# Five of sixteen LayerNorm tiles: mean and variance by accumulating passes on ScalarE

## The chip, the cores and the metric

The kernel runs on one core of a Trainium2 chip. The core has a matrix engine (TensorE, PE in the profile), a vector engine (VectorE, DVE), an activation engine (ScalarE, ACT), a general engine (GpSimd, POOL) and a queue engine that starts copies (SyncE, SP). Each runs its own list of instructions in order and waits for the others through semaphores. The metric is the device time of one execution in microseconds (us); several executions are timed and the median is taken.

## The reference, cut to what matters

The program is a two-layer decoder on X of 2048 tokens by 512 features. Six sublayers are each followed by a LayerNorm without learned weights:

```
x = layernorm(x + attention(x))
x = layernorm(x + long_convolution(ctx, ctx, x))
x = layernorm(x + ternary_linear(x))
x = layernorm(x + gated_delta_rule(x))
x = layernorm(x + decayed_scan(x, ctx))
x = layernorm(x + ternary_mlp(x))

def layernorm(x, eps=1e-05):
    m = mean(x, over the 512 features)
    v = var(x, over the 512 features)
    return (x - m) / sqrt(v + eps)
```

The first of the six norms is done inside the attention stage. The other five are calls of one function, `norm_stage`, and the change is in that function.

## The kernel before, in words

X stays in SBUF for the whole program as 16 tiles of 128 tokens by 512 features in float32. The stages run one after the other, and each ends in a barrier of all engines, so nothing of the next stage starts before the last engine has finished the norm. There is no scheduler: every stage writes out, for each engine, the list of its instructions and the semaphores that they wait for.

`norm_stage` is called five times: norm1 (ahead of the ternary linear layer), norm2 (ahead of the delta rule, which takes most of the program), norm3 (ahead of the decayed scan), norm4 (ahead of the MLP) and norm5 (ahead of the final store). Its plan:

- DVE computes a six-number statistic of each of the 16 tiles (L143, `norm_st`), reduces each to mean and variance (L146, `norm_mv`) and adds the epsilon (L159, `norm_var`, all 16 tiles in one small instruction).
- ACT, which at the start only loads its activation table (L184), takes the logarithm (L186) and the exponential of minus half of it (L188): a first value of 1/sqrt.
- DVE refines that by one Newton step (L162 to L166) and forms the shift `norm_nb` (L176).
- The result is applied by both engines side by side: ACT takes tiles 0 to 6 (L191), DVE tiles 7 to 15 (L179).

norm4 alone is called with `guarded=True`. There DVE first takes the largest absolute value of each tile's rows (L128), forms its reciprocal (L133, `norm_iM`), multiplies all 16 tiles by it (L139) and only then takes the statistics; four small instructions more (L150 to L156) put the guard and the scaling back into the variance.

Copies for a later stage are begun ahead of three of the norms by SP (L83): the weight of the linear layer, the context of the scan, and the two weights of the MLP.

Of the kernel before, what the change touches and what calls it, by code (L numbers as in the profile page):

```python
# [9 lines left out]
ALU = mybir.AluOpType  # L10
ACT = mybir.ActivationFunctionType
# [3 lines left out]
P = 128  # L15
B, S, D = 8, 256, 512
TOK = B * S
NT = TOK // P
# [23 lines left out]
class Parts:  # L42
# [12 lines left out]
    def sb(self, name, shape, dt=F32):  # L55
        return self.ctx.enter_context(self.nc.sbuf_tensor(f"{self.stage}_{name}", shape, dt))
# [45 lines left out]


BY_ACT = 7


def norm_stage(nc, X, name, guarded=False, square=None):

    with ExitStack() as ctx:  # L111
        pt = Parts(nc, name, ctx)
        sb = pt.sb
        st, mv = sb("st", [P, NT, 6]), sb("mv", [P, NT, 2])
        var, rs, t = sb("var", [P, NT]), sb("rs", [P, NT]), sb("t", [P, NT])
        nb = sb("nb", [P, NT])
        M, iM, ov = sb("M", [P, NT]), sb("iM", [P, NT]), sb("ov", [P, NT])
        mxs, gd, sca = pt.counter("max"), pt.counter("guard"), pt.counter("scaled")
        shift = pt.counter("shift")
        stats, mom, ve_, tab, newton, out = (pt.counter(n) for n in ("stats", "mom", "var", "tab", "newton", "out"))  # L120
        block = ctx.enter_context(nc.Block())

        @block.vector
        def _(dve):
            ve = nc.vector
            if guarded:
                for i in range(NT):
                    ve.tensor_reduce(M[:, i:i + 1], X[:, i, :], AX.X, ALU.max, apply_absolute_value=True)\  # L128
                        .then_inc(mxs.sem, 1)
                dve.wait_ge(mxs.sem, mxs.at(NT))  # L130
                ve.tensor_scalar(M[:, :], M[:, :], 1e-10, None, ALU.max).then_inc(gd.sem, 1)
                dve.wait_ge(gd.sem, gd.at(1))
                ve.reciprocal(iM[:, :], M[:, :]).then_inc(gd.sem, 1)  # L133

                ve.tensor_scalar(ov[:, :], M[:, :], 2.0 ** -64, 1e15, ALU.mult, ALU.min).then_inc(gd.sem, 1)
                dve.wait_ge(gd.sem, gd.at(3))
                ve.tensor_tensor(ov[:, :], ov[:, :], ov[:, :], ALU.mult).then_inc(gd.sem, 1)
                for i in range(NT):
                    ve.tensor_scalar(X[:, i, :], X[:, i, :], iM[:, i:i + 1], None, ALU.mult).then_inc(sca.sem, 1)  # L139
            for i in range(NT):  # L140
                if guarded:
                    dve.wait_ge(sca.sem, sca.at(i + 1))
                ve.bn_stats(st[:, i, :], X[:, i, :]).then_inc(stats.sem, 1)  # L143
            for i in range(NT):
                dve.wait_ge(stats.sem, stats.at(i + 1))
                ve.bn_aggr(mv[:, i, :], st[:, i, :]).then_inc(mom.sem, 1)  # L146
            dve.wait_ge(mom.sem, mom.at(NT))
            if guarded:
                dve.wait_ge(gd.sem, gd.at(4))
                ve.tensor_tensor(ov[:, :], ov[:, :], mv[:, :, 1], ALU.mult).then_inc(gd.sem, 1)  # L150
                dve.wait_ge(gd.sem, gd.at(5))
                ve.tensor_scalar(ov[:, :], ov[:, :], float(D), 1.0, ALU.mult, ALU.is_lt).then_inc(gd.sem, 1)

                ve.tensor_tensor(iM[:, :], iM[:, :], iM[:, :], ALU.mult).then_inc(gd.sem, 1)
                dve.wait_ge(gd.sem, gd.at(7))
                ve.scalar_tensor_tensor(var[:, :], iM[:, :], 1e-5, mv[:, :, 1], ALU.mult, ALU.add)\  # L156
                    .then_inc(ve_.sem, 1)
            else:
                ve.tensor_scalar(var[:, :], mv[:, :, 1], 1e-5, None, ALU.add).then_inc(ve_.sem, 1)  # L159

            dve.wait_ge(tab.sem, tab.at(2))
            ve.tensor_tensor(t[:, :], rs[:, :], rs[:, :], ALU.mult).then_inc(newton.sem, 1)  # L162
            dve.wait_ge(newton.sem, newton.at(1))
            ve.scalar_tensor_tensor(t[:, :], t[:, :], -0.5, var[:, :], ALU.mult, ALU.mult).then_inc(newton.sem, 1)  # L164
            dve.wait_ge(newton.sem, newton.at(2))
            ve.scalar_tensor_tensor(rs[:, :], t[:, :], 1.5, rs[:, :], ALU.add, ALU.mult).then_inc(newton.sem, 1)  # L166
            dve.wait_ge(newton.sem, newton.at(3))
            if guarded:
                ve.tensor_tensor(rs[:, :], rs[:, :], ov[:, :], ALU.mult).then_inc(newton.sem, 1)
                dve.wait_ge(newton.sem, newton.at(4))  # L170
            if square is not None:

                ve.tensor_tensor(t[:, :], rs[:, :], rs[:, :], ALU.mult).then_inc(newton.sem, 1)
                dve.wait_ge(newton.sem, newton.at(4))
                ve.tensor_tensor(square[:, :], t[:, :], mv[:, :, 1], ALU.mult).then_inc(newton.sem, 1)
            ve.scalar_tensor_tensor(nb[:, :], mv[:, :, 0], -1.0, rs[:, :], ALU.mult, ALU.mult)\  # L176
                .then_inc(shift.sem, 1)
            for i in range(BY_ACT, NT):
                ve.tensor_scalar(X[:, i, :], X[:, i, :], mv[:, i, 0:1], rs[:, i:i + 1], ALU.subtract, ALU.mult)\  # L179
                    .then_inc(out.sem, 1)  # L180

        @block.scalar
        def _(act):
            nc.scalar.preload_act_table_set("natural_log_exp_and_others")  # L184
            act.wait_ge(ve_.sem, ve_.at(1))
            nc.scalar.activation(t[:, :], var[:, :], ACT.Ln).then_inc(tab.sem, 1)  # L186
            act.wait_ge(tab.sem, tab.at(1))
            nc.scalar.activation(rs[:, :], t[:, :], ACT.Exp, scale=-0.5).then_inc(tab.sem, 1)  # L188
            act.wait_ge(shift.sem, shift.at(1))
            for i in range(BY_ACT):  # L190
                nc.scalar.activation(X[:, i, :], X[:, i, :], ACT.Identity, bias=nb[:, i:i + 1],  # L191
                                     scale=rs[:, i:i + 1]).then_inc(out.sem, 1)
# [2369 lines left out]
def decoder(nc, a, out):  # L2562
# [3 lines left out]
    with ExitStack() as ctx:  # L2566
        X = ctx.enter_context(nc.sbuf_tensor("X", [P, NT, D], F32))
        consts = make_consts(nc, ctx)
        with ExitStack() as nxt:
            ahead = Ahead(nc, "conv", nxt, [("C", [P, KC, B * CH * HW], a["ctx_rev"])], begun=False)  # L2570
            attn_stage(nc, X, consts, ahead, a["x"].rearrange("b (h p) d -> p (b h) d", p=P), a["xT"], a["WqT"],
                       a["WkT"], a["WvT"], a["WoT"])
            conv_stage(nc, X, consts, ahead, a["filters"], a["dskip"], filters)
        with ExitStack() as nxt:
            ahead = Ahead(nc, "ffn0", nxt, [("W", [P, KC, D], a["W0"])])
            square = nxt.enter_context(nc.sbuf_tensor("square", [P, NT], F32))
            norm_stage(nc, X, "norm1", square=square)
            ffn0_stage(nc, X, consts, ahead, a["gamma"], square)
        norm_stage(nc, X, "norm2")
        delta_stage(nc, X, consts, a["Wba"], a["dt_bias"], a["A_log"], a["Wqkv"], a["Wz"], a["Wout"], a["conv_w"],  # L2580
                    a["norm_w"], g_rows)
        with ExitStack() as nxt:
            ahead = Ahead(nc, "decay", nxt, [("C", [P, KC, TOK], a["ctxT"])])
            norm_stage(nc, X, "norm3")
            decay_stage(nc, X, consts, ahead, a["decay"])
        with ExitStack() as nxt:
            ff = a["W1"].shape[2]
            ahead = Ahead(nc, "ffn1", nxt, [("W1", [P, KC, ff], a["W1"]), ("W2", [P, ff // P, D], a["W2"])])
            norm_stage(nc, X, "norm4", guarded=True)
            ffn1_stage(nc, X, consts, ahead)  # L2590
        norm_stage(nc, X, "norm5")
        store_stage(nc, X, out)
# [61 lines left out]
```

## Time and profile before

| what | value |
|---|---|
| median of 3 runs | 3533.2 us (3532.31 to 3538.77) |
| the profiled execution | 3529.42 us, its span 3527.7 us |
| PE busy | 88% of the span |
| DVE busy | 75% |
| ACT busy | 60% |
| POOL busy | 43% |

The span is what the profiler saw from the first to the last instruction of the core; the profiled execution's own time is 1.7 us longer. The shares are means over the whole program; in the five norms PE does nothing at all, so what a norm takes has to be read from the rows of the norm itself.

### The profile page before, as it was taken

The page shows a single profiled execution, that of the slowest core. Times are in us where ns is not written, and L with a number is a line of the kernel's source. Part 1 is how long each engine was busy: PE and PEld are TensorE (multiplying, and loading weights), DVE is VectorE, ACT ScalarE, POOL GpSimd, SP SyncE. Part 2 cuts the span into 40 slices and gives each one's busy share as a digit, 9 for nine tenths or more (in the row PEclk, how much of TensorE's full clock was granted, in tenths as well). Part 3 has the DMA queues.
Part 4 walks back from the last instruction along what each step waited for, and adds up shares of the span by engine and source line. Part 5 has one row for each costly group of instructions (what it writes and reads, how often), then busy time and mean ns, then how long its engine had stood idle before and what let it go on. Part 6 is the DMA issues. An engine that isn't in the chain of part 4 may idle for free. (4 is left out here: it accounts for less than half of the span.)

```text
span 3527.7 us, 82159 instructions
## 1 busy us (share of the span) xinstructions
PE 3090.6 (88%) x29280; PEld 2170.7 (62%) x29280; DVE 2636.8 (75%) x4740; ACT 2127.8 (60%) x5446; POOL 1516.7 (43%) x1853
## 2 busy tenths in 40 slices
PE   6999788347999999999999999999999999983285
PEld 4666565235777676776767767677676777762142
DVE  3444389874888877888778887788877888776875
ACT  4444410135777777777777777777777777763553
POOL 1111177224555454555545555455554555530000
PEclk9999999778999999999999999999999999996698
DMA  4000011001101011010110101101011010101101
GB/s 191 13 13 1 9 39 42 24 21 46 37 20 38 20 34 42 20 38 20 38 38 20 38 20 42 34 20 38 20 44 33 20 37 20 44 8 63 80 1 48
DMA packets 43229, 120.67 MB, mean 34 GB/s; under 512 B 5824, under 2 KB 10048, under 8 KB 39488
## 3 DMA queue, kind: packets, MB, share of 16 engines
q1 hardware_dynamic: 42816, 115.30, 10.6%
q8 instruction: 242, 3.96, 0.5%
q14 instruction: 171, 1.40, 0.1%
HBM read 110.75 MB, written 4.54 MB: 33 GB/s over the span
## 5 line engine op out<-in xcount | busy, mean ns | idle before, releaser
L2020 DVE TENSOR_TENSOR delta_Pb<-delta_bank,delta_lev 128x512 f16<-128x512 f32 x448 | 311.2, 695 | 196.1 <-PE delta_bank L2350 194.6
L1590 POOL TENSOR_SCALAR_AFFINE_SELECT delta_LA<-delta_LA 128x512 f32<-128x512 f32 x128 | 81.2, 635 | 807.0 <-DVE delta_LA L2049 797.6
L2012 DVE SCALAR_TENSOR_TENSOR delta_F<-delta_bank,delta_cw,delta_F 128x510 f32<-128x510 f32 (+1 forms) x512 | 381.2, 745 | 62.4 <-ACT delta_far L1828 50.1
L2324 PE MATMUL delta_bank<-delta_xh,delta_qkvh 128*128 128x512 f16 x1024 | 390.6, 381 | 4.6 <-DVE delta_qkvl L1985 3.1
L2324 PE MATMUL delta_bank<-delta_xl,delta_qkvh 128*128 128x512 f16 x1024 | 390.4, 381 | 0.0
L2324 PE MATMUL delta_bank<-delta_xh,delta_qkvl 128*128 128x512 f16 x1024 | 390.3, 381 | 0.0
L1610 POOL TENSOR_TENSOR delta_F<-delta_F,delta_far 128x506 f32<-128x506 f32 x256 | 277.6, 1084 | 207.0 <-DVE delta_F L2012 207.0
L1822 ACT ACTIVATE delta_F<-delta_bank,delta_cw 128x512 f32<-128x512 f32 x256 | 178.1, 696 | 270.5 <-PE delta_bank L2324 270.2
L2037 DVE CAST delta_XT<-delta_bank 128x512 f16<-128x512 f32 x384 | 263.2, 686 | 78.0 <-PE delta_bank L2369 77.3
L2309 PE MATMUL delta_bank<-delta_zh,delta_xh 128*128 128x256 f16 x1024 | 279.0, 272 | 0.6 <-ACT delta_gz L1850 0.6
L2309 PE MATMUL delta_bank<-delta_zl,delta_xh 128*128 128x256 f16 x1024 | 278.8, 272 | 0.0
L2309 PE MATMUL delta_bank<-delta_zh,delta_xl 128*128 128x256 f16 x1024 | 278.8, 272 | 0.0
L1787 ACT ACTIVATE delta_Xi<-delta_bank 128x512 f16<-128x512 f32 x320 | 189.8, 593 | 147.0 <-PE delta_bank L2365 146.9
L296 POOL TENSOR_TENSOR attn_dg<-ident,attn_ri 128x1024 f32<-128x1024 f32 x32 | 60.6, 1895 | 340.2 <-DVE attn_ri L519 340.2
L2318 PE MATMUL delta_bank<-delta_oh,delta_ch 128*128 128x512 f16 x512 | 195.1, 381 | 8.6 <-DVE X L2151 7.1
L745 PE MATMUL conv_bank<-conv_kv,conv_T 128*128 128x288 f32 x640 | 172.5, 420 | 30.8 <-POOL conv_kv L703 28.8
L2318 PE MATMUL delta_bank<-delta_ol,delta_ch 128*128 128x512 f16 x512 | 194.6, 380 | 0.0
L2318 PE MATMUL delta_bank<-delta_oh,delta_cl 128*128 128x512 f16 x512 | 194.4, 380 | 0.0
L2049 DVE SCALAR_TENSOR_TENSOR delta_LA<-delta_bank,delta_rk,delta_EL 128x512 f32<-128x512 f32 x256 | 179.4, 742 | 7.2 <-ACT delta_EL L1736 4.8
L1837 ACT ACTIVATE delta_F<-delta_F 128x512 f32<-128x512 f32 x256 | 163.5, 639 | 33.2 <-POOL delta_F L1610 28.8
L2151 DVE SCALAR_TENSOR_TENSOR X<-delta_bank,X 128x512 f32<-128x512 f32 x256 | 173.6, 683 | 12.7 <-PE delta_bank L2318 8.1
L1828 ACT ACTIVATE delta_far<-delta_bank,delta_cw 128x512 f32<-128x512 f32 x256 | 176.6, 690 | 0.0
(352 smaller groups left out, 9302.3 us busy)
## 6 DMA issues: line engine op xcount, KB each, us to landing
delta_Gb<-g_rows SPq DMA_DIRECT2D x66, 512.0 KB, 5.4
delta_st_qkv<-in_Wqkv SPq DMA_DIRECT2D x17, 1024.0 KB, 8.7
conv_T<-filters SPq DMA_DIRECT2D x32, 256.0 KB, 3.1
delta_st_zo<-in_Wz SPq DMA_DIRECT2D x16, 512.0 KB, 9.3
delta_st_zo<-in_Wout SPq DMA_DIRECT2D x16, 512.0 KB, 6.4
ffn_ahead_W<-in_W SPq DMA_DIRECT2D x2, 4096.0 KB, 16.7
conv_ahead_C<-in_ctx_rev SPq DMA_DIRECT2D x1, 6144.0 KB, 26.5
attn_xt<-in_xT SPq DMA_DIRECT2D x8, 512.0 KB, 4.2
```

Source lines behind the costliest of these rows:

```text
L1610: gp.tensor_tensor(dst[:, :, 3:256], dst[:, :, 3:256], src[:, :, 0:253], ALU.add)\
L1787: sc.activation(left(Xi[:, :, :], lvl), comp(bank[5], lvl), ACT.Copy).then_inc(g["xc"].sem, 1)
L1822: sc.activation(F[:, i, :], bank[AT[job] % 2][:, :], ACT.Copy, scale=cw_tap(i, 3))\
L1828: sc.activation(far[:, i % 2, :], bank[AT[job] % 2][:, :], ACT.Copy, scale=cw_tap(i, 0))\
L2012: ve.scalar_tensor_tensor(dst, src, cw_tap(i, 3 - lag), dst, ALU.mult, ALU.add)\
L2020: ve.tensor_tensor(left(Pb[:, lvl, :, :], lvl), comp(bank[5], lvl), bc(lev[:, lvl, :].rearrange("p (n s) -> p n s", s=1 << lvl), 1, 8), AL ...
L2037: ve.tensor_copy(right(XT[:, it.u(off) % 2, :, :], lvl), comp(bank[7], lvl))\
L2049: ve.scalar_tensor_tensor(LA[:, it.u(1) % 2, q, :, 0:256], bank[(6, 2)[b_]][:, :].rearrange("p (a i) -> p a i", a=2), rk2[:, 2 * b_:2 * b_ ...
L2151: ve.scalar_tensor_tensor(X[:, tile, :], bank[AT[f"w{t}"] % 2][:, :], CS, X[:, tile, :], ALU.mult, ALU.add).then_inc(g["wadd"].sem, 1)
L2309: ins = te.matmul(bk[:, sub * 256:(sub + 1) * 256], xx[:, kc, tok:tok + P], ww[:, kc, :], start=(r == 0), stop=(r == 11))
L2318: ins = te.matmul(bk[:, :], cc[:, blk, :], ww[:, v_, :], start=(m == 0), stop=(m == 5))
L2324: ins = te.matmul(bk[:, :], ww[:, QKV[job], kc, :], xx[:, kc, tok:tok + 512], start=(m == 0), stop=(m == 11))
```

## The change

DVE's statistics of tiles 0 to 4 go away (`STATS_BY_ACT = 5`), and with them, in norm4, DVE's scaling of these tiles. ACT does instead, after its table load:

- in norm4 alone, the scaling of the five tiles (a copy with a per-partition scale), once `norm_iM` is there;
- five passes of the function Identity over a tile, with the sum over the features accumulated;
- one small instruction that turns the five sums into minus the means;
- five passes of Square with minus the mean as bias, with the sum of squares accumulated.

The passes write their elementwise result to a scratch tile that nothing reads. DVE, after its own eleven tiles, waits for the last of ACT's squares, moves the five means and variances to their places in `norm_mv` in two small instructions, and goes on as before.

```diff
+STATS_BY_ACT = 5
...
-                for i in range(NT):
+                for i in range(SA, NT):
                     ve.tensor_scalar(X[:, i, :], X[:, i, :], iM[:, i:i + 1], None, ALU.mult).then_inc(sca.sem, 1)
-            for i in range(NT):
+            for i in range(SA, NT):
                 if guarded:
-                    dve.wait_ge(sca.sem, sca.at(i + 1))
+                    dve.wait_ge(sca.sem, sca.at(i + 1 - SA))
                 ve.bn_stats(st[:, i, :], X[:, i, :]).then_inc(stats.sem, 1)
-            for i in range(NT):
-                dve.wait_ge(stats.sem, stats.at(i + 1))
+            for i in range(SA, NT):
+                dve.wait_ge(stats.sem, stats.at(i + 1 - SA))
                 ve.bn_aggr(mv[:, i, :], st[:, i, :]).then_inc(mom.sem, 1)
-            dve.wait_ge(mom.sem, mom.at(NT))
+            dve.wait_ge(squares.sem, squares.at(SA + 1))
+            ve.tensor_scalar(mv[:, 0:SA, 0], sm[:, 1, :], -1.0, None, ALU.mult).then_inc(moved.sem, 1)
+            ve.tensor_scalar(mv[:, 0:SA, 1], sm[:, 2, :], 1.0 / D, None, ALU.mult).then_inc(moved.sem, 1)
+            dve.wait_ge(mom.sem, mom.at(NT - SA))
+            dve.wait_ge(moved.sem, moved.at(2))
...
             nc.scalar.preload_act_table_set("natural_log_exp_and_others")
+            if guarded:
+                act.wait_ge(gd.sem, gd.at(2))
+                for i in range(SA):
+                    nc.scalar.activation(X[:, i, :], X[:, i, :], ACT.Copy, scale=iM[:, i:i + 1]).then_inc(sact.sem, 1)
+
+            for i in range(SA):
+                if guarded:
+                    act.wait_ge(sact.sem, sact.at(i + 1))
+                nc.scalar.activation(junk[:, i, :], X[:, i, :], ACT.Identity, accum_out=sm[:, 0, i:i + 1])\
+                    .then_inc(sums.sem, 1)
+            act.wait_ge(sums.sem, sums.at(SA))
+            nc.scalar.activation(sm[:, 1, :], sm[:, 0, :], ACT.Copy, scale=-1.0 / D).then_inc(squares.sem, 1)
+            act.wait_ge(squares.sem, squares.at(1))
+            for i in range(SA):
+                nc.scalar.activation(junk[:, i, :], X[:, i, :], ACT.Square, bias=sm[:, 1, i:i + 1],
+                                     accum_out=sm[:, 2, i:i + 1]).then_inc(squares.sem, 1)
             act.wait_ge(ve_.sem, ve_.at(1))
```

How the instructions stand on the engines is shown at three places. First ACT's list in norm1; norm2, norm3 and norm5 read alike. Before:

```order
L182 UNCONDITIONAL_BRANCH
L184 ACT_TABLE_LOAD
L186 ACTIVATE norm_t<-norm_var 128x16
L188 ACTIVATE norm_rs<-norm_t 128x16
L191 ACTIVATE X<-X,norm_nb,norm_rs 128x512 x7
```

And in the changed kernel, whose line numbers are larger; `norm_junk` is the scratch tile and `norm_sums` holds sums, means and sums of squares:

```order
L192 ACT_TABLE_LOAD
L201 ACTIVATE norm_junk,norm_sums<-X 128x512 x5
L204 ACTIVATE norm_sums<-norm_sums 128x5
L207 ACTIVATE norm_junk,norm_sums<-X,norm_sums 128x512 x5
L210 ACTIVATE norm_t<-norm_var 128x16
L212 ACTIVATE norm_rs<-norm_t 128x16
L215 ACTIVATE X<-X,norm_nb,norm_rs 128x512 x7
```

Between the table load and the logarithm stand eleven instructions more, each accumulating one with a read of the accumulator behind it that this list folds in; no second table load has come.

Second, DVE's list in norm1, from the statistics to the first step that needs ACT. Before:

```order
L143 BN_STATS norm_st<-X 128x6 x16
L146 BN_AGGR norm_mv<-norm_st 128x2 x16
L159 TENSOR_SCALAR norm_var<-norm_mv 128x16
L162 TENSOR_TENSOR norm_t<-norm_rs 128x16
L164 SCALAR_TENSOR_TENSOR norm_t<-norm_t,norm_var 128x16
```

And now:

```order
L147 BN_STATS norm_st<-X 128x6 x11
L150 BN_AGGR norm_mv<-norm_st 128x2 x11
L152 TENSOR_SCALAR norm_mv<-norm_sums 128x5
L153 TENSOR_SCALAR norm_mv<-norm_sums 128x5
L167 TENSOR_SCALAR norm_var<-norm_mv 128x16
L170 TENSOR_TENSOR norm_t<-norm_rs 128x16
```

Five of each kind have left, and two small moves that wait for ACT stand ahead of the variance.

Third, norm4, where ACT's list has one row more than in norm1, the scaling of its tiles (`norm_iM` is the reciprocal of the largest absolute value). ACT in norm4 now:

```order
L192 ACT_TABLE_LOAD
L196 ACTIVATE X<-X,norm_iM 128x512 x5
L201 ACTIVATE norm_junk,norm_sums<-X 128x512 x5
L204 ACTIVATE norm_sums<-norm_sums 128x5
L207 ACTIVATE norm_junk,norm_sums<-X,norm_sums 128x512 x5
L210 ACTIVATE norm_t<-norm_var 128x16
```

Here ACT cannot begin before DVE has formed `norm_iM`. DVE in norm4 now, from there on:

```order
L137 RECIPROCAL norm_iM<-norm_M 128x16
L139 TENSOR_SCALAR norm_ov<-norm_M 128x16
L141 TENSOR_TENSOR norm_ov<-norm_ov 128x16
L143 TENSOR_SCALAR X<-X,norm_iM 128x512 x11
L147 BN_STATS norm_st<-X 128x6 x11
L150 BN_AGGR norm_mv<-norm_st 128x2 x11
L152 TENSOR_SCALAR norm_mv<-norm_sums 128x5
L153 TENSOR_SCALAR norm_mv<-norm_sums 128x5
L158 TENSOR_TENSOR norm_ov<-norm_ov,norm_mv 128x16
```

The scaling, the statistics and the reductions stood at 16 each; all three have lost five.

## Rows read from the trace of the kernel before

**Rows 1.** The page's first line.

```profile
span 3527.7 us, 82159 instructions
```

**Rows 2.** Timeline of norm1: start us, us, engine line op, count, idle before.

```profile
670.31 1.28 ACT L184 ACT_TABLE_LOAD   x1 [28.74 <-PEq L76]
670.35 9.59 DVE L143 BATCH_NORM_STATS2 norm_st<-X 128x6 f32<-128x512 f32 x16 [1.97 <-PEq L76]
679.85 1.15 DVE L146 BATCH_NORM_AGGREGATE norm_mv<-norm_st 128x2 f32<-128x6 f32 x16
681.03 0.17 DVE L159 TENSOR_SCALAR norm_var<-norm_mv 128x16 f32<-128x16 f32 x1
681.24 0.21 ACT L186 ACTIVATE norm_t<-norm_var 128x16 f32<-128x16 f32 x1 [9.65 <-DVE norm_var L159]
```

**Rows 3.** Groups by line, ACT: busy us, mean ns, idle before and releasers.

```profile
L186 ACT ACTIVATE norm_t<-norm_var 128x16 f32<-128x16 f32 x5 | 1.1, 216 | 65.3 <-DVE norm_var L159 38.6 <-DVE norm_var L156 26.7
```

**Rows 4.** Timeline of norm4.

```profile
3269.91 0.25 DVE L133 RECIPROCAL norm_iM<-norm_M 128x16 f32<-128x16 f32 x1
...
3270.32 6.42 DVE L139 TENSOR_SCALAR X<-X,norm_iM 128x512 f32<-128x512 f32 x16
3276.66 9.58 DVE L143 BATCH_NORM_STATS2 norm_st<-X 128x6 f32<-128x512 f32 x16
...
3287.34 0.18 DVE L150 TENSOR_TENSOR norm_ov<-norm_ov,norm_mv 128x16 f32<-128x16 f32 x1
```

**Rows 5.** Timeline of ACT, in the delta rule and in the MLP: accumulating passes.

```profile
3123.36 0.26 ACT L1749 ACTIVATE delta_og<-delta_bank 128x128 f32<-128x128 f32 x1
3123.52 0.19 ACT L1749 ACTIVATION_READ_ACCUMULATOR delta_og<-delta_bank 128x1 f32 x1
3123.61 0.26 ACT L1749 ACTIVATE delta_og<-delta_bank 128x128 f32<-128x128 f32 x1
...
3295.37 1.28 ACT L1070 ACT_TABLE_LOAD   x1 [0.73 <-PEq L53]
3296.66 1.91 ACT L1077 ACTIVATE ffn_jk<-ffn_ahead_W 128x2048 f32<-128x2048 f32 x1
3298.48 0.19 ACT L1077 ACTIVATION_READ_ACCUMULATOR ffn_jk<-ffn_ahead_W 128x1 f32 x1
3298.76 1.91 ACT L1077 ACTIVATE ffn_jk<-ffn_ahead_W 128x2048 f32<-128x2048 f32 x1
```

**Rows 6.** Groups by line and shape, ACT on 512 elements from SBUF.

```profile
L1842 ACT ACTIVATE delta_sq<-delta_F 128x512 f32<-128x512 f32 x128 | 80.7, 631 | 4.1
...
L191 ACT ACTIVATE X<-X,norm_nb,norm_rs 128x512 f32<-128x512 f32 x35 | 25.2, 803 | 4.9 <-DVE norm_nb L176 4.9
L1699 ACT ACTIVATE delta_oh<-delta_st_zo,delta_nws 128x512 f16<-128x512 f32 x32 | 23.5, 733 | 0.0
```

**Rows 7.** Windows, all engines: length, busy of each, PEclk, DMA share, GB/s.

```profile
3210.00:3220.00 10.00, 0.00 (x0) 0.00 (x0) 8.62 (x35) 5.23 (x9) 0.00 (x0) 0.50 0.33 144
3280.00:3290.00 10.00, 0.00 (x0) 0.00 (x0) 9.23 (x38) 0.85 (x3) 0.00 (x0) 0.50 0.00 1
```

**Rows 8.** Windows, PE alone: length, busy, PEclk, DMA share, GB/s.

```profile
762.00:764.00 2.00, 2.00 (x11) 0.50 0.31 76
766.00:768.00 2.00, 1.92 (x18) 1.00 0.70 250
788.00:802.00 14.00, 13.22 (x62) 0.50 0.01 1
866.00:876.00 10.00, 10.00 (x90) 1.00 0.01 2
```

**Rows 9.** Timeline at the delta rule's third loop return, ACT and PE.

```profile
2248.18 0.51 ACT L1734 ACTIVATE delta_EL<-delta_EL,delta_cju 128x256 f32<-128x256 f32 x1 [2.12 <-issue]
2250.34 0.40 ACT L1736 ACTIVATE delta_EL<-delta_EL,delta_cju 128x128 f32<-128x128 f32 x1 [1.65 <-issue]
...
2248.92 0.41 PE L2350 MATMUL delta_bank<-delta_Xi,delta_Lt 128*128 128x64 f16 x8 [1.14 <-issue]
```

More of the change, by code:

```diff
@@ L118, in norm_stage @@
         mxs, gd, sca = pt.counter("max"), pt.counter("guard"), pt.counter("scaled")
-        shift = pt.counter("shift")
+        shift, sact, moved = pt.counter("shift"), pt.counter("scaled_act"), pt.counter("moments_act")
+        SA = STATS_BY_ACT
+        junk, sm = sb("junk", [P, SA, D]), sb("sums", [P, 3, SA])
+        sums, squares = pt.counter("sums"), pt.counter("squares")
         stats, mom, ve_, tab, newton, out = (pt.counter(n) for n in ("stats", "mom", "var", "tab", "newton", "out"))
```

## The prediction, made before the changed kernel ran

> **What bounds the kernel now.** I read the page first, then the timeline of the norms, then the groups of ACT, and last the clock. The page gives the span, 3527.7 us [rows 1]; the profiled execution took 3529.4 us, 3.8 us under the median of 3533.2. All steps below are differences against that execution, and I carry the difference over to the median.
>
> The change touches only the five calls of the norm. Each lies between two barriers of all engines, with the matrix engine idle (0.00 in both windows of [rows 7], which lie in norm3 and norm4), so each microsecond by which a norm's last instruction comes sooner is a microsecond of the program, if nothing behind it gives it back. Inside a norm the chain is DVE's. In norm1 [rows 2] the 16 statistics begin at 670.35 and the reductions at 679.85, so a tile costs 9.50/16 = 0.594 us; the 16 reductions take 1.15 us, 0.072 each; the variance starts at 681.03, and ACT, which loaded its table from 670.31 for 1.28 us, then sat idle for 9.65 us. The group of ACT's logarithm [rows 3] shows that this is no special case: four norms share 38.6 us of this idle time, 9.65 each, and norm4 alone has 26.7. From the variance on the stage is unchanged. The question is therefore when the variance can start in the new kernel: after DVE's eleven tiles, or after ACT's five.
>
> **The price of ACT's work.** ACT's first pass follows its table load closely: in the MLP stage a pass starts 1.29 us after the load's start, at 3296.66 behind 3295.37 [rows 5].
>
> An accumulating pass is two instructions. The pair in the delta rule [rows 5] shows how they fit: the ACTIVATE lasts 0.26, the read starts 0.16 behind its start, so 0.10 before its end, and the next ACTIVATE starts 0.09 behind the read. A pair thus costs the duration of its ACTIVATE less 0.01.
>
> The duration for 512 elements from SBUF: 0.63 us without a per-partition operand (L1842, a Square), 0.73 with one (L1699), 0.80 with two (L191) [rows 6]. Identity has none, Square has one, the bias. So 0.62 a pair for the sums and 0.72 for the squares. No row here shows a Square with bias and accumulation from SBUF. From below it is bounded by 0.62 a pair, as without bias, and the gain would be 0.5 us larger in a norm. From above it is bounded by 0.80, with its 0.19 read and a 0.09 wait behind it and no overlap: 1.08. I take 0.72, since L1699 has the same operands.
>
> Where the next instruction needs the accumulator itself, it waits for the read's end: in the MLP stage the read from 3298.48 lasts 0.19 and the next pass, which waits for it, starts 0.09 after that [rows 5].
>
> **A plain norm** (norm1, 2, 3, 5), counted from the start of the table load. ACT: 1.29, then five sums of 0.62 to 4.39; the last read began 0.09 earlier and ends at 4.49; 0.09 on, at 4.58, the small instruction for the means, 0.21 as the logarithm takes [rows 2] and a few hundredths more, to 4.83; five squares of 0.72 to 8.43, of which the last read ends at 8.53; with 0.1 for the semaphore, DVE hears of it at 8.63. DVE: 0.04 + 11 x 0.594 + 11 x 0.072 = 7.4, so it now waits some 1.2 us for ACT. Then the two moves. From L159's start to ACT's answer 0.21 passes [rows 2], and the second move does not wait for the first, so both take between 0.21 and 0.42; I take 0.3. The variance starts at 8.93. It started at 681.03 - 670.31 = 10.72. Gain 1.8 us, in four norms 7.1. What is late next is ACT's squares, not DVE. Behind the waiting move on DVE stands only the variance; no other engine has work in a norm, so the wait delays nobody else.
>
> **Norm4.** `norm_iM` is ready at 3269.91 + 0.25 = 3270.16 [rows 4]. ACT: five scalings with one per-partition operand, at most 0.73 each without overlap, to 3273.9; five sums, the small step and five squares as above, another 7.2 us, to 3281.1. DVE: a scaling costs (3276.66 - 3270.32)/16 = 0.396 and a tile's statistics and reduction (3287.34 - 3276.66)/16 = 0.668 [rows 4], so five tiles less are 5.3 us and it comes to the moves at 3282.0, 0.9 after ACT. Here DVE stays the bound and nothing waits. Gain 5.3 less 0.3 for the moves: 5.0.
>
> **Sum.** 7.1 + 5.0 = 12.1 us. The profiled execution would come to 3517.3, the median to 3521.1, 0.34% less.
>
> What could take it back. Copies: the scan's context still moves for a third of the window from 3210 to 3220, the middle of norm3, and the MLP's weights have landed before 3280, while norm4's variance came at about 3288 [rows 7]; 1.8 and 5 us less still leave them covered, at no cost. If a cover failed, the stage behind would wait, at most the 5 us gained. POOL and PE have no instruction in a norm, so the second engine's reads meet nobody but DVE. The four more semaphores are freed with the rest at the stage's end; no row shows a price for that, and I set it at nothing, with 0.1 us a norm either way as an estimate from the size of a semaphore's gap in rows 5.
>
> A rule speaks against the plain norms. The Trainium skill, ScalarE: Activation LUTs, section "What ACT_TABLE_LOAD costs", puts a drain of about 1.38 us beside the 1.28 us of a load to a different set. If that drain stood behind the load, ACT would be 1.38 us later in each plain norm and its gain 0.4 us instead of 1.8. The trace disagrees, at least behind the load: the pass at 3296.66 starts 0.01 after the load's end [rows 5].
>
> **The rivals.**
>
> *ACT cannot start right behind its load.* A drain there costs 1.4 us in four norms, 5.6 in all, and nothing in norm4, where ACT has long been idle: 12.1 - 5.6 = 6.5, so 3526.7. For it: in the norms ACT never had work behind the load, so no row shows it there. Against it: rows 5. This is the result that the rule above gives; chance 0.05.
>
> *The clock of TensorE moves.* After norm2 the matrix engine starts the delta rule at the lower of its two levels, 0.50 of full speed (1.2 GHz), and has the full one (2.4 GHz) soon, in the window from 766 [rows 8]. But from 788 to 802 it was busy for 13.2 of 14 us at 0.50 again, after a pause; where it was busy without a gap from 866 to 876 it had 1.00. Such changes need not come at the same work when the stage begins earlier. If the stretch at 788 rose early, up to half of its 13.2 us is gained: 3521.1 - 6.6 = 3514.5. If the work of 866 to 876 fell to 0.50, 10 us are lost: 3531. I find no reason for one sign over the other; chance 0.16, half each.
>
> *Code loading at the loop of the delta rule.* At its loop return ACT waits twice, 2.12 and 1.65 us, for nothing that the profile shows, and PE 1.14 [rows 9]; this comes four times. ACT's program is longer by 42 instructions ahead of the loop (21 in each of norm1 and norm2, reads counted), so the loop stands elsewhere in its code. With one such wait more or less at each return the price is 4 x 1.65 to 4 x 2.12, 6.6 to 8.5 us: 3514.5 or 3529.6; nearer to nothing, since PE waits for itself there. The Trainium skill, Runtime: NRT & Kernel Launch, section "Instruction fetch mechanics", says that code comes in blocks of 256 instructions and that a taken branch to a block not at hand stalls; no row here shows a block. Chance 0.08, half each.
>
> *ACT's passes do not overlap and ACT is late in all five norms: slower.* If each pass cost 0.80 with its read of 0.19 and a wait of 0.09 behind it, the upper bound of the price, a pass is 1.08 instead of 0.67 on average, 0.41 more. A plain norm then loses 10 x 0.41 - 1.8 = 2.3, four lose 9.2; norm4 gains 5.0 - (4.1 - 0.9) = 1.8. Sum 7.4 slower: 3540.6. It decides from 0.26 more per pass on (50 passes x 0.26 = 12.1 + 0.9), and from 0.40 on it is slower by more than 0.2%. Against it: the overlap in rows 5; for it: there the passes read PSUM, or wait for each other. Chance 0.04.
>
> **How the numbers follow.** The forecast, ACT 1.2 us late in four norms and not in norm4, has 0.67: 3521, with its own range of 3517 to 3526. A measurement of this kernel tells a change from none at about 0.2%, 7.1 us. Faster by more: 0.67, and the good halves of the clock and of the code loading, 0.08 and 0.04, less 0.03 for a forecast that lands short: 0.76. Slower by more: 0.04. Within: the bad halves 0.08 + 0.04, the drain 0.05, the 0.03: 0.20. The range reaches from the clock's good case, 3513 with a us for the rest, to its bad one, 3530; left outside is the slower rival and the far ends, under 0.2.
>
> **What would show it.** In norm1 the small step for the means about 4.6 us behind the table load, the last square's read ending near 8.5, DVE waiting about 1.2 us for ACT ahead of its first move, and the variance at 8.9 instead of 10.7. In norm4 no wait of DVE for ACT, and L150's successor about 5.0 us sooner. Right steps with a wrong time would show in the delta rule's stretch, through its clock or its waits for nothing. The forecast is wrong if a pair of Identity costs over 0.9 us, if a read does not start before its pass ends, or if the variance waits for DVE rather than for ACT in a plain norm.

## The result and the profile after

The changed kernel took 3518.99 us in the median of 5 runs (3516.75 to 3524.45) against 3533.2; the ratio is 0.9958, with a 95% interval of 0.9943 to 0.9974, so it is faster, by 0.4%. In a second comparison the same kernel took 3517.2 against 3534.19, ratio 0.9954 (0.9941 to 0.9968).

The page of the profiled execution, its first line and the busy time of the engines:

```profile
span 3522.7 us, 82209 instructions
...
PE 3098.5 (88%) x29261; PEld 2175.7 (62%) x29280; DVE 2619.8 (74%) x4695; ACT 2167.8 (62%) x5556; POOL 1518.5 (43%) x1853
```

The page tells hardly anything: this span is only 5.0 us below the one before [rows 1], while the medians lie 14 us apart. The profiled execution of the changed kernel was the slowest of its five, 3524.45 us. What the change did has to be read inside the norms. The timeline of norm1 (start us, us, engine line op, idle before), which answers to [rows 2]:

```profile
674.72 1.28 ACT L192 ACT_TABLE_LOAD   x1 [28.89 <-PEq L76]
674.76 6.63 DVE L147 BATCH_NORM_STATS2 norm_st<-X 128x6 f32<-128x512 f32 x11 [1.97 <-PEq L76]
676.02 0.63 ACT L201 ACTIVATE norm_junk<-X 128x512 f32<-128x512 f32 x1
676.55 0.19 ACT L201 ACTIVATION_READ_ACCUMULATOR norm_junk<-X 128x1 f32 x1
676.65 0.61 ACT L201 ACTIVATE norm_junk<-X 128x512 f32<-128x512 f32 x1
...
679.22 0.21 ACT L204 ACTIVATE norm_sums<-norm_sums 128x5 f32<-128x5 f32 x1
679.46 0.72 ACT L207 ACTIVATE norm_junk<-X,norm_sums 128x512 f32<-128x512 f32 x1
680.09 0.18 ACT L207 ACTIVATION_READ_ACCUMULATOR norm_junk<-X,norm_sums 128x1 f32 x1
680.18 0.70 ACT L207 ACTIVATE norm_junk<-X,norm_sums 128x512 f32<-128x512 f32 x1
...
681.30 0.82 DVE L150 BATCH_NORM_AGGREGATE norm_mv<-norm_st 128x2 f32<-128x6 f32 x11
...
682.91 0.18 ACT L207 ACTIVATION_READ_ACCUMULATOR norm_junk<-X,norm_sums 128x1 f32 x1
683.12 0.17 DVE L152 TENSOR_SCALAR norm_mv<-norm_sums 128x5 f32<-128x5 f32 x1 [1.00 <-ACT norm_junk L207]
683.20 0.17 DVE L153 TENSOR_SCALAR norm_mv<-norm_sums 128x5 f32<-128x5 f32 x1
683.48 0.17 DVE L167 TENSOR_SCALAR norm_var<-norm_mv 128x16 f32<-128x16 f32 x1
```

DVE ends its eleven tiles at 682.12 and sits idle for 1.00 us until ACT's last accumulator is read. The variance starts 8.76 us after the table load; it was 10.72 [rows 2].

Norm4, from the reciprocal on, answering to [rows 4]:

```profile
3271.15 0.25 DVE L137 RECIPROCAL norm_iM<-norm_M 128x16 f32<-128x16 f32 x1
...
3271.44 3.18 ACT L196 ACTIVATE X<-X,norm_iM 128x512 f32<-128x512 f32 x5 [8.87 <-DVE norm_ov L139]
...
3271.56 4.44 DVE L143 TENSOR_SCALAR X<-X,norm_iM 128x512 f32<-128x512 f32 x11
3274.52 0.61 ACT L201 ACTIVATE norm_junk<-X 128x512 f32<-128x512 f32 x1
...
3281.40 0.19 ACT L207 ACTIVATION_READ_ACCUMULATOR norm_junk<-X,norm_sums 128x1 f32 x1
3282.45 0.83 DVE L150 BATCH_NORM_AGGREGATE norm_mv<-norm_st 128x2 f32<-128x6 f32 x11
3283.19 0.14 DVE L152 TENSOR_SCALAR norm_mv<-norm_sums 128x5 f32<-128x5 f32 x1
...
3283.50 0.18 DVE L158 TENSOR_TENSOR norm_ov<-norm_ov,norm_mv 128x16 f32<-128x16 f32 x1
```

Here it is the other way round: ACT is done at 3281.59, and DVE's moves at 3283.19 show no idle time ahead of them. DVE is the bound.

### The profile page after: what moved, and what is told of

It reads as the page before. It is cut to its first block and busy times, and to the rows that moved or that the text cites. A ratio compares the mean times of both kernels' runs of the same rounds, so it can differ in the third digit from the quotient of the medians.

```text
span 3522.7 us, 82209 instructions
## 1 busy us (share of the span) xinstructions
PE 3098.5 (88%) x29261; PEld 2175.7 (62%) x29280; DVE 2619.8 (74%) x4695; ACT 2167.8 (62%) x5556; POOL 1518.5 (43%) x1853
```

## The experiments

Of each profiled kernel I took the length of the five norms, each from its own table load to the first copy or table load of the next stage, and called all other stages of the run up to the final store "the rest". The medians stand beside a median of the kernel before that was taken with them: 3533.2 us for "changed", 3533.7 for the four rows under it, 3534.2 for the last three. In us:

| kernel | norm1 | norm2 | norm3 | norm4 | norm5 | norms | rest | median |
|---|---|---|---|---|---|---|---|---|
| before | 18.33 | 18.04 | 18.02 | 35.32 | 18.03 | 107.7 | 3406.2 | 3533.2 |
| changed | 16.39 | 16.10 | 16.39 | 30.26 | 16.08 | 95.2 | 3413.8 | 3519.0 |
| norm4 alone | 18.38 | 18.08 | 18.07 | 30.27 | 18.07 | 102.9 | 3411.0 | 3529.4 |
| plain norms alone | 16.43 | 16.13 | 16.42 | 35.65 | 16.12 | 100.8 | 3407.4 | 3524.4 |
| code length alone | 18.34 | 18.05 | 18.03 | 35.31 | 18.03 | 107.8 | 3411.4 | 3534.3 |
| eight tiles | 20.39 | 20.10 | 20.08 | 34.68 | 20.08 | 115.3 | 3410.6 | 3540.6 |
| changed, again | 16.39 | 16.10 | 16.39 | 30.26 | 16.07 | 95.2 | 3406.5 | 3517.2 |
| four tiles | 15.92 | 15.35 | 15.62 | 30.26 | 15.62 | 92.8 | 3404.6 | 3514.6 |
| uncentred | 15.54 | 15.26 | 15.23 | 29.69 | 15.25 | 91.0 | 3407.5 | 3514.0 |

The norms of the changed kernel are 12.5 us shorter, and the medians 14.2 and 17.0. For the second comparison I had expected 12.5 by the norms or 14 by the first medians, so 17.0 is more than either. My theory A was that the gain is the norms' own and all else is scatter between executions. Theory B was that ACT's longer code, which moves the delta rule's loop, gives a part of it.

**Norm4 alone.** The number of ACT's tiles is made one for the plain norms and one for norm4, and the first is set to nothing:

```diff
-STATS_BY_ACT = 5
+STATS_PLAIN, STATS_GUARDED = 0, 5
...
-        SA = STATS_BY_ACT
+        SA = STATS_GUARDED if guarded else STATS_PLAIN
```

> Five tiles on ACT in norm4 alone; the four plain norms as before. Theory A (the gain is the norms' own, stage by stage, the rest is scatter between executions): norm4 5.1 us shorter as in the changed kernel's trace (35.3 to 30.3 from its table load to the next stage), plain norms 18.0 as before, total 5.1 us less, about 3528. Theory B (a part of the measured 14 us comes from ACT's code standing elsewhere at the delta rule's loop): the code ahead of the loop is as before, so ACT's second wait at each loop return (1.6 us, L1736 before) stays, and again 5 us or less.

Measured: 3529.4 against 3533.7, ratio 0.9977 (0.9959 to 0.9995); 4.3 us less where 5.1 were expected; norm4 is 30.27 long, the others within 0.05 of before. Both theories had named about this gain, so the run does not separate them.

**The plain norms alone.**

```diff
+STATS_PLAIN, STATS_GUARDED = 5, 0
```

> Five tiles on ACT in the four plain norms; norm4 as before. Theory A: each plain norm 1.9 us shorter (18.0 to 16.1), total 7.6 us less, about 3525.6. Theory B: ACT's code ahead of the delta loop is 42 instructions longer as in the changed kernel, the second wait at each loop return is gone, and the gain is 9 to 14 us.

Measured: 3524.4, ratio 0.9973 (0.9962 to 0.9984). The norms give 7.0, the median 9.4. The plain norms gave 7.3 of the expected 7.6, and norm4, whose code is unchanged, is 0.33 longer: the stage behind it starts 1.03 us after ACT's last tile instead of 0.73. The median's gain lies at the lower end of what B expected, so this run does not separate the two either.

**Code length alone.** The kernel before, with small copies where ACT was idle:

```diff
+PAD = 21
...
+            if name in ("norm1", "norm2"):
+                for i in range(PAD):
+                    nc.scalar.activation(pad[:, i, :], X[:, i % NT, 0:8], ACT.Copy)
             act.wait_ge(ve_.sem, ve_.at(1))
```

> The kernel before with 21 small copies of 8 elements on ACT in norm1 and in norm2, in the time in which ACT sits idle for DVE's statistics (9.65 us); their results are read by nobody. ACT's code ahead of the delta loop is as long as in the changed kernel, and no work on the path has changed. Theory A: the second wait of ACT at the loop returns goes, the time does not: within 2 us of before. Theory B: 2 to 7 us less.

Measured: 3534.3, ratio 0.9999 (0.9990 to 1.0008): no change. The waits for nothing that the profile shows (us in total, times, longest), first of ACT and PE in the kernel before, then in this one:

```profile
ACT delta_EL L1734 <- issue: 6.9, 4, 2.1
ACT delta_EL L1736 <- issue: 6.6, 4, 1.7
...
PE delta_bank L2350 <- issue: 5.3, 4, 1.6
```

```profile
ACT delta_EL L1739 <- issue: 7.2, 4, 2.1
...
PE delta_bank L2355 <- issue: 6.3, 4, 1.8
```

ACT's second wait at the loop returns [rows 9] is gone, 6.6 us of it, and no gain came of it. PE's own wait at the same returns stayed; that it is 1.0 longer in total says little, as it lies between 5.2 and 6.6 in three profiles of the changed kernel. Theory B, which rests on ACT's code, had expected 2 to 7 us less; the interval leaves room for 3.5 at most, and the median shows nothing.

**Eight tiles on ACT**, in all five norms:

```diff
+STATS_PLAIN, STATS_GUARDED = 8, 8
```

> Eight tiles on ACT in all five norms. Theory A, by the measured prices of a tile on ACT (0.61 for the sum and 0.71 for the squares, in norm4 0.64 more): in a plain norm the squares end 3 x 1.32 = 4.0 us later than with five tiles, the variance starts at 12.7 us from the table load against 10.7 before and 8.8 with five, so 2.0 us slower than before in each of four norms; norm4 about 0.8 faster than before. Total 7 us slower, about 3540. The rival (ACT's passes become cheaper or dearer in a longer run, or something other than ACT's last square ends the wait): plain norms not at 20.0 us from table load to the next stage.

Measured: 3540.6, ratio 1.0019 (1.0010 to 1.0028), 6.9 us slower. Each plain norm is 2.05 or 2.06 us longer than before, norm4 0.64 shorter. Its norm1 at the end of ACT's passes:

```profile
683.35 0.19 ACT L211 ACTIVATION_READ_ACCUMULATOR norm_junk<-X,norm_sums 128x1 f32 x1
683.57 0.17 DVE L154 TENSOR_SCALAR norm_mv<-norm_sums 128x8 f32<-128x8 f32 x1 [6.96 <-ACT norm_junk L211]
...
683.92 0.18 DVE L170 TENSOR_SCALAR norm_var<-norm_mv 128x16 f32<-128x16 f32 x1
```

DVE now waits 6.96 us. Three tiles more on ACT cost 4.0 us in norm1 (16.39 to 20.39), 1.33 each, as the prices of the passes give it. What ends the wait is ACT's last square. This is the slower side of the same mechanism, reached by a larger share instead of dearer passes. That the time equals the 3540.6 of the prediction's slower rival is chance, as that rival had come to it by another price.

**Four tiles in the plain norms**, five in norm4:

```diff
+STATS_PLAIN, STATS_GUARDED = 4, 5
```

> Four tiles on ACT in the plain norms, five in norm4. If ACT's last square sets the variance in the plain norms with five tiles (DVE waits 1.0 us there), then with four ACT is done at 6.9 us from its table load, DVE with twelve tiles at 8.1, nobody waits, and the variance starts at 8.35 instead of 8.76: 0.4 us less in four norms, 1.6 in all against the changed kernel. The rival (DVE's wait is not on the path, or the moves are): no gain, or a loss of 0.7 us a norm, the price of DVE's twelfth tile.

Measured: 3514.6, ratio 0.9947 (0.9934 to 0.9961). Norm1, where DVE has become the bound:

```profile
676.73 0.19 ACT L211 ACTIVATION_READ_ACCUMULATOR norm_junk<-X,norm_sums 128x1 f32 x1
677.04 0.89 DVE L151 BATCH_NORM_AGGREGATE norm_mv<-norm_st 128x2 f32<-128x6 f32 x12
677.85 0.14 DVE L154 TENSOR_SCALAR norm_mv<-norm_sums 128x4 f32<-128x4 f32 x1
...
678.16 0.17 DVE L170 TENSOR_SCALAR norm_var<-norm_mv 128x16 f32<-128x16 f32 x1
```

ACT is done 0.9 us before DVE's moves, which wait for nothing. Norm1 and norm5 gain 0.47 and 0.46 us against the changed kernel, as expected; norm2 and norm3 0.75 and 0.77. The 0.3 more have a place in the traces, though no reason: in norm2 DVE starts its statistics 0.25 ahead of ACT's table load, from which the length is counted, instead of 0.04 behind it; and behind norm3 the next stage starts 0.73 after ACT's last tile, where in the changed kernel it was 1.04.

**Uncentred squares**, five tiles in the plain norms and six in norm4. ACT's step for the means and the bias go; DVE subtracts the squared mean:

```diff
-            nc.scalar.activation(sm[:, 1, :], sm[:, 0, :], ACT.Copy, scale=-1.0 / D).then_inc(squares.sem, 1)
-            act.wait_ge(squares.sem, squares.at(1))
...
-                nc.scalar.activation(junk[:, i, :], X[:, i, :], ACT.Square, bias=sm[:, 1, i:i + 1],
+                nc.scalar.activation(junk2[:, i, :], X[:, i, :], ACT.Square,
                                      accum_out=sm[:, 2, i:i + 1]).then_inc(squares.sem, 1)
...
+                ve.scalar_tensor_tensor(sm[:, 1, :], sm[:, 0, :], -1.0 / (D * D), sm[:, 0, :], ALU.mult, ALU.mult)\
+                    .then_inc(moved.sem, 1)
...
+                ve.scalar_tensor_tensor(mv[:, 0:SA, 1], sm[:, 2, :], 1.0 / D, sm[:, 1, :], ALU.mult, ALU.add)\
+                    .then_inc(moved.sem, 1)
```

> The squares are taken of the tile itself and the squared mean is subtracted by DVE, so that the second pass needs no bias and does not wait for the means; five tiles in the plain norms, six in norm4. A square then costs 0.61 instead of 0.71 and the step for the means (0.45 us with its waits) is gone from ACT: the last read ends at 7.5 us instead of 8.4, as DVE is done with its eleven tiles (7.4), the variance starts at about 7.9, 0.9 less in each of four norms; norm4 0.5 to 1 less; in all about 4 us less than the changed kernel, some 16.5 less than before. The rival (the bias operand costs nothing in a run of such passes, so that only the step for the means is saved): 0.45 a norm, 2 us in all.

Measured: 3514.0, ratio 0.9947 (0.9933 to 0.9960). The plain norms are 0.83 to 1.16 us shorter than in the changed kernel, norm4 0.57: 4.2 together. Of norm3's 1.16, 0.29 is again the later start of the next stage that the changed kernel had there. The square's group here (busy us, mean ns), and norm1 at the end of the passes:

```profile
L212 ACT ACTIVATE norm_junk<-X 128x512 f32<-128x512 f32 x26 | 15.9, 613 | 0.0
```

```profile
679.30 0.14 DVE L154 TENSOR_SCALAR norm_mv<-norm_sums 128x5 f32<-128x5 f32 x1
679.33 0.18 ACT L212 ACTIVATION_READ_ACCUMULATOR norm_junk<-X 128x1 f32 x1
...
679.62 0.17 DVE L159 SCALAR_TENSOR_TENSOR norm_mv<-norm_sums 128x5 f32<-128x5 f32 x1
679.90 0.17 DVE L175 TENSOR_SCALAR norm_var<-norm_mv 128x16 f32<-128x16 f32 x1
```

A square without the bias takes 613 ns instead of 709, so the bias did have a price, and the two engines end their work within 0.2 us of each other. This version has the shortest norms of all. Against the changed kernel its median is 3.2 us lower, in runs that scatter by more; the four-tile kernel cannot be told from it by time. It also computes the variance by another formula, the mean of the squares less the square of the mean, which loses digits where a row's mean is large against its spread.

**The kernel before, three times more, and the changed one once more**, to see where executions scatter.

> The kernel before, profiled once more. Norms: 107.7 us together, as in its first profile, within 0.2. Everything else took 3406.2 us in that profile, whose execution was 4 us under the median: if the scatter of executions lies in the unchanged stages, the rest is 3406 to 3415 here, most of it in the attention stage (670 to 675 us to norm1) and in the delta rule (2441 to 2443). The rival (norms that scatter): norms off 107.7 by a us or more.

> As the one before it: norms 107.7 within 0.2, the rest 3406 to 3415.

> As the one before it: norms 107.7 within 0.2, the rest 3406 to 3415.

> The changed kernel, profiled once more: norms 95.2 within 0.2; the rest within the same 3406 to 3415 as that of the kernel before, if it has no part in the gain; lower than that of the three profiles of before, by 2 us and more, if it has.

Measured: single executions of 3528.4, 3532.5 and 3535.2, and 3518.6. The norms were 107.72, 107.71 and 107.73, and 95.19. The rest was 3405.1, 3409.2 and 3411.9, and 3407.9. With the profiles above, the rest of before lies from 3405 to 3412 in four profiles and that of the changed kernel from 3406 to 3414 in three. Three small misses: the first rest is 0.9 under the expected range, norm1 began in that profile at 669.2 instead of 670 or later, and one delta rule took 2444.0 instead of 2443 at most. So the norms repeat within 0.05 us and differ by 12.5. The rest scatters by 7 in either kernel, with means of 3408.1 before and 3409.4 changed, so that these profiles show no gain in it. What the medians give beyond 12.5, 1.7 and 4.5 us, is inside both intervals of the ratio: 12.5 of 3533 is a ratio of 0.9965.

This does not close the matter. In all five comparisons with shorter plain norms (changed, changed again, plain norms alone, four tiles, uncentred) the median falls by 1.7 to 4.7 us more than the norms; in the other three it lies between 0.6 less and 0.7 more. Three of the five share one set of runs of the kernel before, and in each the norms' gain lies inside the interval, but all five point one way. One difference in the rest goes with it. In the kernel before DVE has ten short waits in the delta rule for nothing that the profile shows, 2.4 us in total:

```profile
DVE delta_Pb L2020 <- issue: 1.4, 5, 0.3
DVE delta_LA L2049 <- issue: 1.0, 5, 0.2
```

They stand in all profiles with unchanged plain norms and in none with changed ones; that includes eight tiles, where the median gives only 0.7 more. DVE's list ahead of that loop is 16 instructions shorter in the changed kernel, eight in each of norm1 and norm2, and the run of the code length alone left DVE's list as it was. Whether these waits cost the program anything no run tests: from norm2's end to norm3's table load the delta rule takes 2441.2 to 2444.0 us in the four profiles of the kernel before and 2440.7 to 2442.9 in the three of the changed one.

Most of the scatter stands ahead of the first changed instruction: norm1 began between 669.2 and 674.7 us in these seven profiles. A part of it goes with the clock in the attention stage. Windows from 300 to 400 us, PE alone (length, busy, PEclk, DMA share, GB/s), in the first profile of the kernel before, with norm1 at 670.3, and of the changed one, at 674.7:

```profile
300.00:400.00 100.00, 90.22 (x792) 0.96 0.01 1
```

```profile
300.00:400.00 100.00, 90.97 (x772) 0.93 0.00 1
```

The code of the stage is the same, and the granted clock is 0.93 instead of 0.96. In the other five of the seven profiles 0.96 goes with a start of norm1 at 669.2 to 670.4, 0.95 with 671.7 and 0.94 with 674.3. That the clock is the whole of these 4 us is not shown.

## Why the prediction held, point by point

**Where the variance starts.** The main step held: in plain norms ACT's last square sets it, in norm4 DVE. Predicted 8.93 us behind the table load, measured 8.76. Underway: ACT's first pass 1.30 behind the load's start (1.29 predicted); a pair 0.61 for sums and 0.70 to 0.71 for squares, a few hundredths more for the first of each (0.62 and 0.72); the means' step at 4.50 (4.58); the last read's end at 8.37 (8.53); DVE's wait 1.00 (about 1.2); the moves 0.36 to the variance (0.3). The groups of the whole run show the two prices again (busy us, mean ns):

```profile
L207 ACT ACTIVATE norm_junk<-X,norm_sums 128x512 f32<-128x512 f32 x25 | 17.7, 709 | 0.2
L201 ACT ACTIVATE norm_junk<-X 128x512 f32<-128x512 f32 x25 | 15.4, 617 | 0.0
```

The square's 709 ns came lower than the 733 of the row that I had taken it from [rows 6].

**The four plain norms.** Predicted 1.8 each, 7.1 together; measured 1.94, 1.94, 1.63 and 1.95, 7.5. Norm3 falls short by 0.3: its variance is as early as the others', but the next stage starts 1.04 us after ACT's last tile instead of 0.71. It does so in all three profiles of the changed kernel, and with four tiles it does not, so it belongs to the build and not to the scatter; the runs do not say why. The prediction had held everything behind the variance to be unchanged, and that failed here.

**Norm4.** Predicted 5.0, measured 5.06. The step on ACT's lead was mis-sized: 0.9 predicted, 1.6 measured, mostly because I had charged the five scalings at 0.73 without overlap; the first sum starts 3.08 after the first of them does, 0.62 each. It was off the path and cost the sum nothing.

**The sum.** 12.1 predicted, 12.5 measured in the norms. That it came so near is in part luck: the variance came 0.17 earlier than predicted in each plain norm, and norm3's late end took about half of that back. The time forecast for the median, 3521.1, was carried over from one profiled execution; the measured medians are 2 and 4 us lower, 0.4 of it by the norms and the rest within the scatter of the unchanged stages, or by what is left open above. Both medians lie in the forecast's own range of 3517 to 3526, so the margin left for the clock and the code was not needed. Its upper end, 3530, was a us short of the clock's bad case as I had summed it, 3531.

**The rivals.** *ACT cannot start behind its load*: no; the pass at 676.02 starts 0.02 after the load's end. The Trainium skill, ScalarE: Activation LUTs, section "What ACT_TABLE_LOAD costs", counts a drain of some 1.38 us to a switch; behind the load it does not stand here. It does not stand ahead of it either: in the delta rule of the changed kernel, where ACT goes back and forth between two table sets, the load at 858.54 starts 0.02 us after the pass ahead of it ends, and the next pass 0.01 after the load's end. *The clock moves to other work*: not in the stretch that I had named. The low stretch at the start of the delta rule moved with the stage, here in windows of PE of the changed kernel (length, busy, PEclk, DMA share, GB/s):

```profile
768.00:770.00 2.00, 1.97 (x16) 1.00 0.95 385
790.00:803.00 13.00, 13.00 (x61) 0.50 0.00 0
866.00:878.00 12.00, 12.00 (x112) 1.00 0.01 1
```

They answer to [rows 8]: the stage began 1.3 us later in this profile, and the lower level (1.2 GHz) falls on the same stretch of work. *Code loading*: the wait that I had named went, its price did not come. With 42 instructions more ahead of it, ACT's second wait at each loop return vanished, and in the run of norm4 alone, with the code ahead of the loop as before, it stayed. That fits what the Trainium skill, Runtime: NRT & Kernel Launch, section "Instruction fetch mechanics", says, that a taken branch to code not at hand stalls; that these waits are loads of code no row shows. I had bounded the price at 6.6 to 8.5 us, and the run of the code alone shows none that can be measured. For DVE's list, which became shorter, I had named no such case. *ACT late in all norms*: not with five tiles, but with eight.

## What to carry to other kernels

Work moved to an idle engine is worth what it takes off the path until the idle engine ends last, so work out both ends first: here five tiles were one too many in a plain norm, since DVE waited 1.00 us, and one pass without its bias and without the small step between the passes was worth 0.8 us a norm. Price an accumulating pass on ACT at the duration of its ACTIVATE alone, which held here for both kinds. And where executions scatter by 7 us, compare the lengths of the changed stages in the traces, which repeat within 0.05 us here from one execution of a kernel to the next, before any story is told of the medians.

## What the runs showed of the hardware that was not expected

The read of the accumulator lasts 187 ns, and with it a pass costs no more than its own duration, as predicted: a square lasts 709 ns, and the next one starts 0.70 to 0.71 us after its start. But the read is not free. The five scalings of norm4 last as long and have no read, and they start 0.62 us apart:

```profile
L196 ACT ACTIVATE X<-X,norm_iM 128x512 f32<-128x512 f32 x5 | 3.2, 710 | 8.9 <-DVE norm_ov L139 8.9
```

The seven passes at a norm's end, also without a read, show the same: each lasts 802 ns, and all seven take 5.05 us, so they start 0.71 apart. Passes without a read thus overlap by about 0.09 us here, and accumulating ones hardly at all; as the functions differ, the comparison is close and not exact.

Moving a loop in ACT's code by 42 instructions removed one of two waits at each of its returns (1.57 to 1.72 us each time in the first profile) without a gain that the times show.
